# Linear attention on one core: ScalarE writes the even and odd heads' queries straight from PSUM

### Which function is being tuned?

```python
qkv = x @ w_qkv.T + b_qkv                      # x is layer-normed
inter  = einsum('bhcd,bhde->bhce', qb * decay_q, S)
scores = einsum('bhcd,bhed->bhce', qb, kb) * dmask
intra  = einsum('bhce,bhed->bhcd', scores, vb)
S_new  = lam_c * S + einsum('bhcd,bhce->bhde', kb * decay_k, vb)
x = x + (inter + intra) @ w_out.T + b_out
```

### Which lines change?

ScalarE writes QE and QO itself, as activations from PSUM with the 0/1 column as the scale and a bias that was multiplied by the same column once at the start of attention. It still writes QR (the whole query), now as the last of each group. VectorE's four multiplications of a tile are taken out; it still makes QD from QR, after the tile's last eviction. The order of ScalarE's evictions in a tile was QR0, KT0, QR1, KT1 and is QE0, QO0, KT0, QR0, QE1, QO1, KT1, QR1.

```diff
+        bq_even = sb("bq_even", [P, G])
+        bq_odd = sb("bq_odd", [P, G])
+        biases_cut = sem("biases_cut")
 # ScalarE
             def attention():
                 deviation(1, 0, B)
                 act.wait_ge(attn_w_in, 16 * 9)
+                nc.scalar.mul(bq_even[:, :], bqk_s[:, 0:G], const("even")).then_inc(biases_cut, 1)
+                nc.scalar.mul(bq_odd[:, :], bqk_s[:, 0:G], const("odd")).then_inc(biases_cut, 1)
+                act.wait_ge(biases_cut, 2)
...
                     act.wait_ge(a_qd, t + 1)
-                    for n, dst in ((0, QR[:, 0]), (2, KT[:, 0]), (1, QR[:, 1]), (3, KT[:, 1])):
-                        nc.scalar.activation(dst, bank[4][:, n * P:(n + 1) * P], ACT.Identity,
-                                             bias=bqk_s[:, n:n + 1]).then_inc(a_qk, 1)
+                    for g in range(G):
+                        from_psum = bank[4][:, g * P:(g + 1) * P]
+                        nc.scalar.activation(QE[:, g], from_psum, ACT.Identity, bias=bq_even[:, g:g + 1],
+                                             scale=const("even"))
+                        nc.scalar.activation(QO[:, g], from_psum, ACT.Identity, bias=bq_odd[:, g:g + 1],
+                                             scale=const("odd")).then_inc(a_q, 1)
+                        nc.scalar.activation(KT[:, g], bank[4][:, (2 + g) * P:(3 + g) * P], ACT.Identity,
+                                             bias=bqk_s[:, 2 + g:3 + g]).then_inc(a_qk, 1)
+                        nc.scalar.activation(QR[:, g], from_psum, ACT.Identity,
+                                             bias=bqk_s[:, g:g + 1]).then_inc(a_qk, 1)
 # TensorE
                 def scores(t, g):
-                    pe.wait_ge(a_qk, t * 4 + (2 * g + 3))
+                    pe.wait_ge(a_qk, t * 4 + (2 * g + 2))
 # VectorE
                 def queries(t):
-                    for g in range(G):
-                        dve.wait_ge(a_qk, t * 4 + (2 * g + 2))
-                        v.tensor_scalar(QE[:, g], QR[:, g], const("even"), None, ALU.mult)
-                        v.tensor_scalar(QO[:, g], QR[:, g], const("odd"), None, ALU.mult).then_inc(a_q, 1)
+                    dve.wait_ge(a_qk, t * 4 + 5)
                     v.tensor_tensor(QD, QR, const("decay_q").rearrange("p (g c) -> p g c", g=G),
                                     ALU.mult).then_inc(a_qd, 1)
```

### What does the profiler show before the change?

One profiled execution on the slowest core, in us unless ns is written; L12 is line 12 of the kernel. 1 busy time (PEld: TensorE's weight loads), 2 busy tenths in 40 slices (PEclk: granted clock), 3 DMA queues, 4 the chain that ended last, 5 costly groups with the idle time before them and its releaser, 6 DMA issues.

```text
span 762.1 us, 20524 instructions
## 1 busy us (share of the span) xinstructions
PE 624.3 (82%) x7404; PEld 554.3 (73%) x7405; DVE 460.7 (60%) x980; ACT 304.5 (40%) x892; POOL 321.1 (42%) x282
## 2 busy tenths in 40 slices
PE   1423777999999999659999997248999999999964
PEld 1213666999999896558888885148899999999753
DVE  6988896444444542558999988962544444444434
ACT  2959976334443332022323324235344433444200
POOL 1604154677777653011010001324567777776300
PEclk9855899999999999659999997558999999999975
DMA  9994423464444431910000000315444444444193
GB/s 299 375 386 101 142 77 73 129 159 123 118 115 111 117 98 66 314 55 2 2 0 0 0 2 1 111 44 173 109 119 113 115 115 121 120 118 110 49 320 121
DMA packets 109223, 90.02 MB, mean 118 GB/s; under 512 B 68608, under 2 KB 97792, under 8 KB 108800
## 3 DMA queue, kind: packets, MB, share of 16 engines
q1 hardware_dynamic: 97856, 58.58, 27.6%
q0 software_dynamic: 11328, 30.95, 13.2%
HBM read 52.27 MB, written 21.76 MB: 97 GB/s over the span
## 4 chain that ended last, share of the span: by engine, by line
PE 62%; DVE 13%; issue 6%; DMA 6%; ACT 5%; SPq 4%; POOL 1%; ACTq 0%; DVEq 0%; POOLq 0%
PE PS L857 61%; SPq L528 3%; DMA A<-expert_rows 2%; DVE W L1256 2%; ACT A L764 2%; DMA xn_rows<-A 1%; DMA X<-x 1%; DVE A L1309 1%; ACT A L745 1%; DVE A L1477 1%; ACT A L642 1%; ACT A L687 1%; DVE A L1319 1%; DVE A L1475 1%; DMA expert_rows<-A,place 1%
## 5 line engine op out<-in xcount | busy, mean ns | idle before, releaser
L857 PE MATMUL PS<-A,W 128*128 128x128 f16 (+1 forms) x3796 | 250.2, 228 | 26.0 <-DVE W L1256 16.5
L857 PEld LDWEIGHTS PS<-A,W 128*128 (+1 forms) x3796 | 241.4, 107 | 34.1 <-DVE W L1256 18.1
L764 ACT ACTIVATE A<-PS,b1s 128x128 f32<-128x128 f32 x600 | 161.5, 390 | 226.2 <-PE PS L857 226.2
L857 PE MATMUL PS<-W,A 128*128 (+1 forms) x1898 | 238.8, 282 | 3.2 <-DVE A L1477 2.7
L857 PEld LDWEIGHTS PS<-W,A 128*128 128x128 f16 (+1 forms) x1898 | 192.2, 104 | 30.0 <-issue 2.2
L555 POOL DMA_INDIRECT A<-xn_rows,token x118 | 165.6, 1403 | 109.2 <-DVE token L1436 54.1
L1475 DVE CAST A<-A 128x1280 f16<-128x1280 f32 x58 | 48.6, 839 | 205.3 <-ACT A L764 201.6
L572 POOL DMA_INDIRECT expert_rows<-A,place x118 | 119.3, 1011 | 113.9 <-DVE A L1485 95.7
L857 PE MATMUL PS<-A 32*128 32x128 f32 (+3 forms) x1248 | 71.7, 286 | 24.2 <-ACT A L745 21.1
L1477 DVE TENSOR_TENSOR A<-A 128x1280 f16<-128x1280 f32 x58 | 86.6, 1492 | 2.0
L857 PEld LDWEIGHTS PS<-A 32*128 32x128 f32 (+3 forms) x1248 | 57.3, 151 | 36.1 <-DVE A L1403 17.9
(11 more groups left out here) (160 smaller groups left out, 384.5 us busy)
## 6 DMA issues: line engine op xcount, KB each, us to landing
W<-w SPq DMA_DIRECT2D x24, 640.0 KB, 10.4
A<-expert_rows SPq DMA_DIRECT2D x24, 512.0 KB, 8.7
xn_rows<-A SPq DMA_DIRECT2D x8, 512.0 KB, 7.0
A<-b SPq DMA_DIRECT2D x2, 1536.0 KB, 8.2
X<-x SPq DMA_DIRECT2D x4, 512.0 KB, 5.9
out<-X SPq DMA_DIRECT2D x8, 256.0 KB, 3.0
A<-xn_rows,token POOLq DMA_INDIRECT x118, 2.8
expert_rows<-A,place POOLq DMA_INDIRECT x118
```

The costliest lines, as they stand in the source:

```text
L764: return nc.scalar.activation(into[q][:, (c * W + u) * P:(c * W + u + 1) * P], hidden(q, c)[:, u * P:(u + 1) * P], ACT.Relu, bias=b1s[:, b ...
L857: return nc.tensor.matmul(out_, l, r, start=start, stop=stop_, skip_group_check=True)
```

### How long did it take before?

| what | value |
|---|---|
| median of the runs | 763.59 us |
| profiled execution: its own time / its span | 763.96 us / 762.1 us |
| TensorE matmul busy | 624.3 us (82%) |
| VectorE busy | 460.7 us (60%) |
| ScalarE busy | 304.5 us (40%) |
| GpSimd busy | 321.1 us (42%) |
| evictions of queries and keys (line 687): first / last start | 340.6 / 457.4 us |
| chain of waits, largest shares | TensorE 62%, VectorE 13%, issue 6%, DMA 6%, ScalarE 5% |

### What was predicted before the run?

The prediction took TensorE to bound attention, 63.06 us busy of 64.00. To 763.6 us it added 15 x 1.03 = 15.5 us for the later copy and about 0.4 us at the start: 779.5 us, range 773 to 786 us.

### Did it help?

The kernel now needs 2.4% more time.

| | before | after |
|---|---|---|
| median of the runs | 764.19 us (760.01 to 765.07, 4 runs) | 781.25 us (778.44 to 785.83, 4 runs) |
| profiled execution, time / span | 763.96 / 762.1 us | 780.8 / 779.0 us |
| attention, from VectorE's last scale for its first tiles to VectorE's last addition to X (starts) | 334.85 to 465.29 = 130.44 us | 332.23 to 485.48 = 153.25 us |
| the rest of the span | 631.7 us | 625.8 us |

The kernel became slower: the ratio is 1.0236, 95% interval 1.0182 to 1.029. Attention grew by 22.81 us. The code outside it is the same and took 5.9 us less in this pair of profiles.

The account below looks back on a forecast made before the run.

Parts of the forecast that it names:

- TensorE sets the pace, and freeing VectorE gives nothing: Steady attention: TensorE, busy 63.06 of 64.00 us, was the limit, so removing four VectorE multiplications a tile would gain nothing.
- The wait before the first scores stays the same: Before a tile's first scores: the keys, third eviction, would end 0.89 us after the start, as today, keeping TensorE's 0.38 us wait.
- The copy is pushed back by 4 x 0.26 = 1.03 us a tile: ScalarE's copy to AT: four more evictions would delay it, leaving TensorE idle about 1.0 us more a tile before the output projection.
- VectorE's decayed queries start about 0.9 us later, less than TensorE's shift, so that adds nothing: VectorE's decayed queries in each tile: a start about 0.9 us later, less than TensorE's shift, was to add no time.
- The whole: 15 x 1.03 + 0.4 = 15.9 us: Whole kernel: 15.5 us over 15 tiles, the last having no new queries, plus about 0.4 us at the start.
- the two bias products and their wait: Start of attention: two small bias products with their wait were to add about 0.4 us, estimated from a 0.22 us one-column activation.

### Why the direction and the time came out as forecast, and which term was too small

The main cause: ScalarE's copy of the attention rows to AT stands behind the evictions in its program, TensorE needs AT for the output projection and takes its work in order, and with eight evictions instead of four, four of them with a scale column, that projection starts 1.39 us later in a tile (3.01 us after the first eviction, 1.62 before). A tile grew from 7.77 to 9.16 us. The kernel before, with nothing added but four such evictions into a tile that nobody reads, took 9.17 us a tile and 782.9 us in all, against 762.85 us without them: it has the whole loss with all of VectorE's work in place.

- *TensorE sets the pace, and freeing VectorE gives nothing.* Right. TensorE went from 63.06 to 53.93 us busy of 64, and VectorE's 14.5 us less of work bought nothing.
- *The wait before the first scores stays the same, since three evictions in a row take as long as one eviction and VectorE's two products.* Wrong: the scores started at 1.27 us instead of 0.94, and the wait went from 0.38 to 0.71 us. Without the scale columns they started at 1.09 us, so 0.18 us of the 0.33 is the scale of two of the three evictions. The other 0.15 is how soon TensorE follows: its weight load came 0.20 us behind the end of the keys' eviction (394.93 to 395.13) and had come 0.05 us behind VectorE's product (395.52 to 395.57). In TensorE's program the wait for the keys is the first of three in a row, so two are still to be passed when the keys come last; that these take the time is likely, but was not tried. It cost nothing in the changed kernel, where the later wait for AT covers it. The later start showed once that wait was gone: with the copy moved ahead of the second group and the masking moved up too, 0.34 us a tile came from it.
- *The copy is pushed back by 4 x 0.26 = 1.03 us a tile.* The step that failed, in size: it measured 1.35 us for the copy and 1.39 for the tile. The 0.26 was read from evictions with a bias column and a constant scale. With a scale column the next eviction starts 0.35 us later, and one takes 0.465 us instead of 0.368. Without the scale, and all else of the change kept, the tile went to 8.80 us, that is 1.03 over before, the forecast's term. The Trainium skill (ScalarE: Activation LUTs, "What ACT_TABLE_LOAD costs") says that each per-partition pointer operand of an activation adds about 93 ns, and the trace agrees: 465 - 368 = 97 ns. An estimate by that page's figure, 4 x 93 ns = 0.37 us a tile, comes near the 0.36 us that leaving the scale out saved.
- *VectorE's decayed queries start about 0.9 us later, less than TensorE's shift, so that adds nothing.* Right in what followed, small in size: they started 1.25 us later (2.57 us after the first eviction, 1.32 before), against TensorE's 1.39. It added nothing: with the four spare evictions, where the decayed queries start as early as before, a tile took the same 9.17 us. But it is a second limit close behind. With the copy to AT moved ahead of the second group's evictions, VectorE's product with decay_k became what TensorE waited for (1.53 us), and the tile took 9.51 us. Of that, 0.42 us came from a collision between VectorE and GpSimd: a tile of that run that escaped it took 9.09. There the last eviction stood 0.26 us later than in the changed kernel, so VectorE alone would have held the changed kernel's tile at about 9.09 - 0.26 = 8.8 us, an estimate, 0.3 under what AT made of it. When VectorE's masking was moved ahead of the decayed queries as well, the tile fell to 8.42 us.
- *The whole: 15 x 1.03 + 0.4 = 15.9 us.* Measured 781.25 - 764.19 = 17.1 us, in the range, but with misses against each other, so that it came this close is in part luck. Attention alone grew by 22.8 us. 20.0 of it lie in the 15 tiles of which the copy stands behind the next tile's evictions, 1.33 us each where 1.03 was forecast: 16.4 over twelve intervals from one first eviction to the next, 2.4 over the last two, 1.2 behind the last. 0.6 lie ahead of the first eviction, where the two bias products and their wait cost 0.5. The other 2.2 lie between the first two tiles' evictions (7.14 us before, 9.39 after), where no output projection stands; the forecast had no term for them. There TensorE waited 0.70 us for the last eviction before it transposed the next tile's columns. And the granted clock was 0.75 and 0.82 in the two windows of 4 us from 340 us, where it was 0.95 and 1.00 before. Without the scale columns, where the clock did not fall in this place (0.92 and 1.00), the same interval grew by 0.6 us only. The rest of the kernel took 5.9 us less in this pair of profiles, 2.6 ahead of attention and 3.3 behind it. Its instructions are the same. Part of the difference ahead of attention lies in the stretch below, before and then after (stretch, busy us of TensorE, its weight loads, VectorE, ScalarE and GpSimd with their instructions, granted clock, share and GB/s of the DMA):

```profile
120.00:160.00 40.00, 34.87 (x448) 32.20 (x446) 19.75 (x26) 18.25 (x63) 25.07 (x22) 0.96 0.44 119
```

```profile
120.00:160.00 40.00, 36.48 (x486) 33.80 (x485) 20.64 (x27) 18.95 (x65) 26.79 (x23) 1.00 0.53 130
```

The same 40 us held 486 matmuls instead of 448, at a clock of 1.00 instead of 0.96, long before any changed instruction. Outside attention the other four kernels took 629 to 634 us. So this part varies from execution to execution by some us, and that it favoured the changed kernel here is not shown to come from the change: the kernel with the four spare evictions, whose attention took 0.5 us less than the changed kernel's, took 1.65 us more in all. What makes the clock vary was not tried.

### What carries over to other kernels?

Moving work to an engine that is 40% busy is not free: find what stands behind the new work in that engine's program order, and who waits for it. Here a copy behind the evictions fed the pacing engine within 0.11 us. When one such wait is taken away, look for the next before counting the gain: a second one, VectorE's late release, lay about 0.3 us behind the first, and moving the copy alone made a tile longer, 9.51 us instead of 9.16. And cost an added instruction by a row with the same operands, a scale column included, not by its neighbour.

### What did the runs show of the hardware?

- A 128x128 eviction from PSUM took 0.368 us with a bias column and 0.465 us with a bias and a scale column, and the next one started 0.26 or 0.35 us later. On an engine that runs several in a row, the spacing is what counts.
- In the kernel with only the copy moved, a VectorE instruction of one column (128x1, two operands in SBUF) took 0.71 us where it started at 403.22 us, 0.03 us after a GpSimd addition of 128x256 that ended at 403.91. Where it started at 375.11 us, 0.18 us before that addition, it took 0.16 us, and the tile took 9.09 us instead of 9.51. The Trainium skill (SBUF — State Buffer, "SBUF: two separate sides") says that a VectorE operation with two SBUF inputs and a GpSimd operation that reads SBUF exclude each other for the whole of the one that came first; these rows agree. The forecast for that kernel had no such term.
- TensorE's weight load came 0.20 us behind the end of the eviction that it waited for last (394.93 to 395.13; the wait for it is the first of three in a row), and 0.05 us behind the end of VectorE's product (395.52 to 395.57; a later one of the three). The cause was not tried.
